# 41 unread matmuls, gathers one product later, and prepared weights at other products, in a conv-attention kernel on eight cores

## The chip, the cores and the metric

The kernel runs on one Trainium2 chip, the same program on each of its 8 cores, one image of the batch per core. The cores share nothing. The metric is device microseconds of the slowest core. The engines are TensorE (PE: matmuls and transposes; PEld is its weight load), VectorE (DVE), ScalarE (ACT), GpSimd (POOL) and SyncE (SP, which issues the DMAs). TensorE's clock has two levels, 1.2 and 2.4 GHz, granted by a throttle; the profile gives the granted share as 0.50 or 1.00.

## The reference, cut to what matters

```
x = x + conv_attn(group_norm(x))        # layer 0
t = tokens(x)
t = t + linear_attn(layer_norm(t))      # layer 1
t = t + ffn8(layer_norm(t))             # both products on values rounded to 8 bits

def conv_attn(x):                       # 3 heads of 32 channels, window 7 x 7
    q, k, v = w_qkv @ x + b_qkv         # 1x1 projection
    a = conv7x7([q * scale, k], w_dm) + b_dm + bias_table   # 49 logits a pixel and head
    a = softmax(a, axis=49)
    out = sum over the 49 window places of v(shifted) * a
    return w_proj @ out + b_proj
```

Each image is 96 x 56 x 56.

## The kernel before, in words

One Python function, `order()` (line 111), writes the order of the work by hand as one list of tuples. Each engine's program runs through that list and takes the entries that it has a function for, so an entry's place sets its place in the queue of every engine that works on it. Engines wait for one another by semaphores only, and each engine runs its own instructions strictly in its order.

**Start.** The image arrives by DMA. TensorE meanwhile runs unread matmuls ("spins", `spin`, line 590): 128 x 512 products of the upper 16 bits of the image's values into a bank that nobody reads. VectorE makes the group norm; TensorE transposes the projection's weights (line 609), VectorE takes their absolute values, TensorE sums them (line 613, waiting for `abs_ok`) for a power-of-two scale, and one spin follows (line 616). Then come the *gathers* of head 0: `raw(h, n)`, n = 0 to 3, is a product of the normalised image with the weights of q and k (line 656), which ScalarE copies, scaled, into `dx` as the six shifted rows that the fast convolution takes (line 865). Before its first gather copy, ScalarE's queue has `taps_first`, a copy of two of seven columns of the convolution's weights into `s_tap` (line 862, `al<-ah` in the profile, since tiles share memory); between its gathers 1 and 2 it has `sum_sq`, a square with a running sum over these weights (line 877); after gather 3 `taps_last`, a second tap copy. VectorE makes the other three columns under the same name `taps_first` (`single`, line 1070). VectorE transforms each gather as it comes (`xfp`, line 1135), takes the scale (`largest`, `scales`, line 1087), and ScalarE can then copy the first transformed weights (`w`, line 865, `wch`).

**Convolution.** The 7 x 7 convolution is a Winograd scheme: for each of three heads, seven products (k = 0 to 6), each of 24 f16 matmuls (the last 12) of 128 x 419, in groups of 12 (`conv`, line 677). The operands of product k of the next head are made while the products of this head run: the head's four gathers `raw`, four transforms `xf` on VectorE, then a high and a low f16 part (`qk`) on ScalarE and GpSimd. Into heads 1 and 2 are woven the four softmax units of the head before: `soft_max` (TensorE transposes the logits, line 717; VectorE takes the maximum and subtracts; ScalarE the exponential, line 959), `soft_exp` (VectorE's sum, reciprocal and product), `probs` (TensorE transposes back, line 730; ScalarE a high part `ah`, line 862; VectorE a low part `al`, line 1272). The dictionaries `early`, `mid` and `late` place other entries around the two groups of a product: in `mid` and `late` stand the gathers of the heads 1 and 2. Gather n of head 2 on TensorE waits for ScalarE's copy of the gather before it, since all use one bank.

**Prepared weights.** `prep(n)`, n = 0 to 10, is one transpose or small product on TensorE (lines 692 to 704) and one ScalarE copy each: 0 the projection's weights, 1 the query's, 2 to 7 the 8-bit layer's, 8 to 10 the three heads' value weights times 0. They stand at the ends of the products (1,1) to (2,4), one at each, and each waits for the copy of the one before.

**Last softmax.** The last head's four softmax units (8 to 11) have no convolution beside them. The first two are taken together, with the first window transposes (`turn`, `windows`, line 749) and three groups of spins, 3 + 6 + 3 (`spin`, into the bank of the prepared weights). The value sums (`value_sum`, line 767), the projection (`project`, line 778) and the last two units follow, then the token layers.

Of the kernel before, what the change touches and what calls it, by code (L numbers as in the profile page):

```python
# [80 lines left out]
STRIPS = 5  # L81
WPART, WFREE = 112, NO * KH * NO // 112
# [28 lines left out]
def order():  # L111

    out = [("taps_first",), ("raw", 0, 0), ("raw", 0, 1), ("sum_sq",), ("raw", 0, 2), ("raw", 0, 3), ("taps_last",),
# [5 lines left out]
            (0, 3): [("raw", 1, 1)], (0, 4): [("raw", 1, 3)], (1, 1): [("xf", 1, 2)], (1, 2): [("raw", 2, 1)],  # L119
            (1, 3): [("raw", 2, 3), ("xf", 1, 3)], (2, 1): [("xf", 2, 2)], (2, 3): [("xf", 2, 3)],  # L120
            (0, 5): [("strip", 2)], (0, 6): [("strip", 3)],
            (2, 6): [("strip", 4)]}
    mid = {(0, 3): [("raw", 1, 0)], (0, 4): [("raw", 1, 2)], (1, 2): [("raw", 2, 0)], (1, 3): [("raw", 2, 2)]}
    prep = 0
    for h in range(NH):
        for k in range(NP):
# [19 lines left out]
            if h == 1 and k == 0:  # L146
                out += [("image_bias",), ("quantise",)]
            elif h and prep < 11:
                out.append(("prep", prep))
                prep += 1  # L150
    out += [("turn", 0), ("windows", 0)]
    out += [("evac", NH - 1, INF)]
    g = UNITS - 4
    out += [("turn", 1), ("turn", 2), ("spin", 3), ("soft_max", g), ("soft_max", g + 1), ("spin", 6), ("soft_exp", g),
            ("soft_exp", g + 1), ("turn", 3), ("spin", 3), ("probs", g), ("windows", 1), ("probs", g + 1),
            ("windows", 2), ("turn", 4), ("windows", 3), ("turn", 5), ("windows", 4), ("windows", 5)]
# [24 lines left out]
def build(nc, x_d, w_qkv, b_qkv, w_dm, b_dm, table, w_proj, b_proj, wqkv1, bqkv1, wff, bff,  # L181
          w1, b1, w2, b2, out_d):
    ctx = ExitStack()
    with ctx:
# [13 lines left out]
        prep_ps = PS[7]  # L198
# [386 lines left out]
        def _(e):  # L585
# [22 lines left out]
            for m in range(2):  # L608
                e.transpose(PS[6 + m][0:C, 0:C], s_qkv[:, m, :], ident[0:C, 0:C]).then_inc(wqk_pe, 1)
            e.wait_ge(abs_ok, 1)  # L610
# [5 lines left out]
            spin(1, tok1_ps)  # L616
# [66 lines left out]
            def prep(n):  # L683

                b = prep_ps
                if n == 0:
                    e.wait_ge(w_in, 16 * NW)
                    e.wait_ge(const_ok, N_CONST)
                else:
                    e.wait_ge(prep_ok, n)  # L690
# [169 lines left out]
        def _(e):  # L860
# [68 lines left out]
            def prep(n):  # L929
                e.wait_ge(prep_pe, n + 1)  # L930
                b = prep_ps
# [90 lines left out]
        def _(e):  # L1022
# [352 lines left out]
            run({"taps_first": single, "largest": largest, "scales": scales, "xfp": first_part, "comb": combine, "w": weights_low, "low": low, "xf": transform, "bias": bias, "quantise": quantise, "qk": qk,  # L1375
# [28 lines left out]
```

## Time and profile before

| | us |
|---|---|
| median of 3 runs | 300.46 (300.02 to 300.63) |
| the profiled execution | 301.09 |
| its span on the slowest core (core 5) | 299.4 |
| spans of the eight cores | 293.4 to 299.4 |
| PE busy on core 5 | 244.5 (82%) |
| DVE busy on core 5 | 215.1 (72%) |
| ACT, POOL busy on core 5 | 134.5 (45%), 70.0 (23%) |

The span runs from a core's first instruction to its last. Busy times are sums over the span; a matmul's end is modelled, so busy times of PE include its pipeline. The rows further down are of three kinds: lines of a timeline (start, duration, engine, line, operation, operands, and in brackets the idle time before with what ended it), sums over stretches, and steps of the chain of work that ended last.

### The profile page before, as it was taken

How to read it: one execution, taken by the hardware profiler on the slowest of the kernel's cores; microseconds unless marked ns; L12 is line 12 of the kernel's file. 1: busy time of each engine (PE TensorE's matmuls, PEld its weight loads, DVE VectorE, ACT ScalarE, POOL GpSimd, SP SyncE). 2: the span in 40 equal slices, each digit the busy share in tenths (PEclk: the TensorE clock that was granted, in tenths of full speed). 3: DMA queues.
4: the chain of work that ended last, by engine and by line, in shares of the span. 5: the costliest groups of instructions: out<-in, count | busy, mean ns of one | idle time of the engine just before them, and what ended most of it. 6: DMA issues, size and time to landing. Idle time of an engine off the chain costs nothing.

```text
span 299.4 us, 5182 instructions; the slowest of 8 cores (293.4 to 299.4 us)
## 1 busy us (share of the span) xinstructions
PE 244.5 (82%) x1931; PEld 162.7 (54%) x1931; DVE 215.1 (72%) x518; ACT 134.5 (45%) x256; POOL 70.0 (23%) x100
## 2 busy tenths in 40 slices
PE   1897789999996997996998598989999847697551
PEld 0333467556663574674765497568888533353320
DVE  2787798756987488868888866487777632678962
ACT  1075224643655333223234555356777310077882
POOL 8502002111321102211130020042222240224442
PEclk9959959999999899799999755699999975759775
DMA  6820000000000000000000000000000000000111
GB/s 158 200 52 2 1 0 2 0 0 2 1 0 0 2 0 2 2 0 0 2 0 0 0 2 3 1 2 2 2 2 4 1 0 2 0 1 23 47 43 49
DMA packets 3680, 4.59 MB, mean 15 GB/s; under 512 B 2246, under 2 KB 3303, under 8 KB 3607
## 3 DMA queue, kind: packets, MB, share of 16 engines
q1 hardware_dynamic: 3656, 4.27, 5.8%
q8 instruction: 15, 0.25, 0.3%
q14 instruction: 9, 0.07, 0.1%
HBM read 3.07 MB, written 1.20 MB: 14 GB/s over the span
## 4 chain that ended last, share of the span: by engine, by line
PE 43%; DVE 34%; issue 8%; ACT 6%; POOL 5%; DMA 2%; POOLq 0%; DVEq 0%; ACTq 0%
PE bank L677 11%; PE bank L749 6%; PE bank L778 6%; PE bank L767 5%; PE bank L656 3%; POOL trs L567 3%; DVE pl L1135 3%; DVE exw L1263 2%; DVE al L1272 2%; PE bank L590 2%; PE bank L638 2%; DVE lg L1097 2%; DMA x<-in_x 2%; DVE gx L1135 2%; DVE tst L1293 2%
## 5 line engine op out<-in xcount | busy, mean ns | idle before, releaser
L677 PE MATMUL bank<-qkh,wch 128*98 128x419 f16 x156 | 56.3, 361 | 2.6 <-DVE wcl L1125 2.1
L677 PE MATMUL bank<-qkl,wch 128*98 128x419 f16 x156 | 55.5, 356 | 0.0
L677 PE MATMUL bank<-qkh,wcl 128*98 128x419 f16 x156 | 55.4, 355 | 0.0
L561 POOL TENSOR_TENSOR qkl<-pl,qkh 128x465 f16<-128x465 f32 x18 | 20.5, 1137 | 108.6 <-ACT qkh L862 108.6
L1277 DVE TENSOR_TENSOR vl<-bank,vh 100x388 f16<-100x388 f32 x49 | 25.0, 557 | 11.6 <-ACT vh L862 11.6
L677 PEld LDWEIGHTS bank<-qkh,wch 128*98 128x98 f16 x156 | 20.2, 129 | 16.6 <-issue 3.8
L959 ACT ACTIVATE ex<-ex,sc 98x392 f32<-98x392 f32 x12 | 7.5, 622 | 43.5 <-DVE ex L1249 43.5
L677 PEld LDWEIGHTS bank<-qkh,wcl 128*98 128x98 f16 x156 | 20.2, 130 | 9.5
L749 PE MATMUL bank<-ident,strip 97*100 97x97 f32 x196 | 24.3, 274 | 1.0 <-DVE vl L1277 1.0
L677 PEld LDWEIGHTS bank<-qkl,wch 128*98 128x98 f16 x156 | 20.3, 130 | 7.6
L862 ACT ACTIVATE vh<-bank 100x388 f16<-100x388 f32 x49 | 21.8, 500 | 1.7 <-PE bank L749 1.2
L749 PEld LDWEIGHTS bank<-ident,strip 97*100 97x100 f32 x196 | 19.7, 144 | 2.2 <-DVE vl L1277 1.6
L767 PE MATMUL bank<-ah,vh 100*128 100x48 f16 x196 | 19.9, 191 | 0.0
L778 PE MATMUL bank<-z_sb,ph 97*96 97x448 f32 x42 | 19.3, 600 | 0.7 <-ACT zx L862 0.7
L862 ACT ACTIVATE qkh<-pl 128x465 f16<-128x465 f32 x21 | 12.2, 583 | 16.4 <-DVE pl L1135 16.4
L767 PE MATMUL bank<-ah,vl 100*128 100x48 f16 x196 | 19.6, 190 | 0.0
L767 PE MATMUL bank<-al,vh 100*128 100x48 f16 x196 | 19.6, 190 | 0.0
L590 PE MATMUL bank<-x 96*128 96x512 bf16 x45 | 13.6, 448 | 6.5 <-DMA x<-in_x 6.5
L767 PEld LDWEIGHTS bank<-ah,vh 100*128 100x128 f16 x196 | 17.8, 102 | 1.5 <-issue 1.5
L767 PEld LDWEIGHTS bank<-al,vh 100*128 100x128 f16 x196 | 17.4, 102 | 2.0 <-issue 2.0
L865 ACT ACTIVATE wch<-bank,wsc 128x392 f16<-128x392 f32 x13 | 7.2, 587 | 24.4 <-PE bank L638 23.2
L767 PEld LDWEIGHTS bank<-ah,vl 100*128 100x128 f16 x196 | 17.1, 101 | 0.0
(192 smaller groups left out, 514.6 us busy)
## 6 DMA issues: line engine op xcount, KB each, us to landing
out<-xo SPq DMA_DIRECT2D x7, 168.0 KB, 2.1
ah<-in_L_conv_w_dm SPq DMA_DIRECT2D x1, 600.2 KB
pl<-in_L_conv_w_dm SPq DMA_DIRECT2D x1, 600.2 KB, 12.4
x<-in_x SPq DMA_DIRECT2D x1, 504.0 KB, 5.6
x<-in_x SPq DMA_DIRECT2D x1, 336.0 KB, 6.5
x<-in_x SPq DMA_DIRECT2D x2, 168.0 KB, 7.8
ws<-in_L_ffn_W SPq DMA_DIRECT2D x2, 144.0 KB
ws<-in_L_conv_w_qkv SPq DMA_DIRECT2D x1, 108.0 KB
```

The source lines that it names most:

```text
L561: e.tensor_tensor(qkl[:, k, :], pl[:, k, :], qkh[:, k, :], ALU.subtract).then_inc(qk_lo, 1)
L567: e.tensor_tensor(trs[:, n % 2, :], trs[:, n % 2, :], mhalf[0:PT, :], ALU.pow).then_inc(trs_ok, 1)
L590: e.matmul(bank[:, 0:512], x1_high[:, 0:128], x1_high[:, 0:512], start=True, stop=True)
L656: last = e.matmul(raw_bank(g)[64 * f:64 * f + 64, 0:(r1 - r0) * WP], wqk[:, h, :], xp_v[:, 2 * r0 + f:2 * r1:2, :], start=True, stop=True)
L677: last = e.matmul(conv_bank(gg), wt[:, weight(k, part), y * 2 * NO:(y + 1) * 2 * NO], rhs, start=(part == 0 and y == 0 and term == 0), sto ...
L749: last = e.transpose(win_ps[q % 3][0:NQ, b * CA:(b + 1) * CA], strip_buf[t % STRIPS][:, o:o + NQ], ident[0:CA, 0:CA])
L767: last = e.matmul(z_ps[zg % 2][:, o:o + NH * T * T], v[:, q % VR, b, :], a[0:NQ, blk, :], start=(n == 0), stop=(n == 2))
L778: last = e.matmul(proj_ps[0:C, 0:CP], ph[:, h, :], zv[:, :, h * T * T:(h + 1) * T * T], start=(h == 0), stop=(h == NH - 1))
L862: return e.activation(out, in_, ACT.Copy)
L959: e.activation(ex[:, g % 2, :, :], ex[:, g % 2, :, :], ACT.Exp, scale=sc[0:HB, lg_back:lg_back + 1]).then_inc(ex_ok, 1)
L1135: e.scalar_tensor_tensor(out, a, by, b, ALU.mult, ALU.add).then_inc(xf_ok, 1)
L1277: e.tensor_tensor(vl[:, q % VR, :, 0:CA], win_v(q), vh[:, q % VR, :, 0:CA], ALU.subtract)\
```

## The change

Four things. In the start, ScalarE's order becomes gather 0, gather 1, `taps_first`, gather 2, `sum_sq`, gather 3, `taps_last` (VectorE's own part is renamed `taps_dve` and keeps its place); three spins are put ahead of the wait for `abs_ok`, and two stand where one stood. The gathers of head 2 move from the products 2 and 3 of head 1 to its products 3 and 4. The prepared weights stand at the eleven products of `PREP_SLOTS`, four of them in head 0 and none after (2,2), and are taken in the order `PREP`, the value weights third to fifth; the semaphore counts follow the place, not the number. At the last softmax the spins become 8 + 8 + 6 and two new groups of 7, ahead of window transposes 4 and behind window transposes 5.

```diff
+PREP = (0, 1, 8, 9, 10, 2, 3, 4, 5, 6, 7)
+PREP_SLOTS = ((0, 1), (0, 2), (0, 3), (0, 4), (1, 1), (1, 2), (1, 3), (1, 4), (2, 0), (2, 1), (2, 2))
...
-    out = [("taps_first",), ("raw", 0, 0), ("raw", 0, 1), ("sum_sq",), ("raw", 0, 2), ("raw", 0, 3), ("taps_last",),
+    out = [("taps_dve",), ("raw", 0, 0), ("raw", 0, 1), ("taps_first",), ("raw", 0, 2), ("sum_sq",), ("raw", 0, 3), ("taps_last",),
...
-            (0, 3): [("raw", 1, 1)], (0, 4): [("raw", 1, 3)], (1, 1): [("xf", 1, 2)], (1, 2): [("raw", 2, 1)],
-            (1, 3): [("raw", 2, 3), ("xf", 1, 3)], (2, 1): [("xf", 2, 2)], (2, 3): [("xf", 2, 3)],
+            (0, 3): [("raw", 1, 1)], (0, 4): [("raw", 1, 3)], (1, 1): [("xf", 1, 2)], (1, 3): [("xf", 1, 3), ("raw", 2, 1)],
+            (1, 4): [("raw", 2, 3)], (2, 1): [("xf", 2, 2)], (2, 3): [("xf", 2, 3)],
...
-    mid = {(0, 3): [("raw", 1, 0)], (0, 4): [("raw", 1, 2)], (1, 2): [("raw", 2, 0)], (1, 3): [("raw", 2, 2)]}
+    mid = {(0, 3): [("raw", 1, 0)], (0, 4): [("raw", 1, 2)], (1, 3): [("raw", 2, 0)], (1, 4): [("raw", 2, 2)]}
...
-            elif h and prep < 11:
+            elif (h, k) in PREP_SLOTS:
                 out.append(("prep", prep))
                 prep += 1
...
-    out += [("turn", 1), ("turn", 2), ("spin", 3), ("soft_max", g), ("soft_max", g + 1), ("spin", 6), ("soft_exp", g),
-            ("soft_exp", g + 1), ("turn", 3), ("spin", 3), ("probs", g), ("windows", 1), ("probs", g + 1),
-            ("windows", 2), ("turn", 4), ("windows", 3), ("turn", 5), ("windows", 4), ("windows", 5)]
+    out += [("turn", 1), ("turn", 2), ("spin", 8), ("soft_max", g), ("soft_max", g + 1), ("spin", 8), ("soft_exp", g),
+            ("soft_exp", g + 1), ("turn", 3), ("spin", 6), ("probs", g), ("windows", 1), ("probs", g + 1),
+            ("windows", 2), ("spin", 7), ("turn", 4), ("windows", 3), ("turn", 5), ("windows", 4), ("spin", 7), ("windows", 5)]
...
+            spin(3, tok1_ps)
             e.wait_ge(abs_ok, 1)
...
             last.then_inc(sum_mm, 1)
-            spin(1, tok1_ps)
+            spin(2, tok1_ps)
```

## Rows read from the trace of the kernel before

**Rows 1.** List of cores: time from first to last instruction, mean granted clock.
```profile
core 1: 298.8 us, clock 0.876
...
core 5: 299.4 us, clock 0.860
```
**Rows 2.** Sums over stretches, core 5, start: length, busy time by engine, granted clock.
```profile
11.00:14.40 3.40, 2.06 (x13) 0.95 (x11) 1.99 (x10) 0.00 (x0) 1.48 (x5) 1.00 0.69 151
14.40:21.20 6.80, 6.80 (x27) 2.73 (x29) 6.17 (x11) 4.28 (x4) 0.00 (x0) 0.50 0.32 67
```
**Rows 3.** Timeline of core 5, gathers of head 0.
```profile
15.86 6.08 PE L656 MATMUL bank<-xp,wqk 97*64 97x496 f32 x16
16.19 1.81 ACT L862 ACTIVATE al<-ah 49x896 f32<-49x896 f32 x1 [14.10 <-DMA ah<-in_L_conv_w_dm]
...
17.89 0.85 ACT L865 ACTIVATE dx<-bank,sc 128x720 f32<-128x720 f32 x1
...
19.48 0.87 ACT L865 ACTIVATE dx<-bank,sc 128x720 f32<-128x720 f32 x1 [0.74 <-PE bank L656]
...
20.24 1.34 ACT L877 ACTIVATE pl<-pl 112x1372 f32<-112x1372 f32 x1
...
25.53 0.52 DVE L1087 TENSOR_SCALAR wsc<-gk,sc 128x7 f32<-128x7 f32 x1
26.09 1.07 ACT L865 ACTIVATE wch<-bank,wsc 128x392 f16<-128x392 f32 x2 [1.28 <-DVE wsc L1087]
```
**Rows 4.** Timeline of core 1, gather products of head 0.
```profile
16.89 6.68 PE L656 MATMUL bank<-xp,wqk 97*64 97x496 f32 x16
```
**Rows 5.** Chain of work that ended last, core 5, heads 0 and 1: start, duration.
```profile
69.35 0.77 ACT dx L865
...
93.71 0.85 ACT dx L865
94.61 1.05 PE bank L656 x4
```
**Rows 6.** Timeline of core 5, ahead of product 3 of head 1.
```profile
95.45 1.04 DVE L1272 TENSOR_TENSOR al<-bank,ah 100x392 f16<-100x392 f32 x2
95.59 0.29 PE L694 MATMUL bank<-ident,wa 97*96 97x97 f32 x1
```
**Rows 7.** Sums over stretches, core 5: ahead of product (1,3) and of head 2.
```profile
91.80:95.70 3.90, 1.10 (x6) 0.31 (x6) 2.96 (x8) 2.52 (x5) 0.59 (x1) 1.00 0.00 0
...
117.50:120.20 2.70, 0.23 (x3) 0.10 (x2) 1.62 (x4) 1.81 (x5) 1.07 (x1) 1.00 0.00 0
```
**Rows 8.** Timeline of core 5: product (1,2)'s second group, head 2's first softmax.
```profile
88.80 0.38 PE L677 MATMUL bank<-qkh,wch 128*98 128x419 f16 x1
...
128.36 0.50 PE L717 MATMUL bank<-ident,lg 98*98 98x98 f32 x4
```
**Rows 9.** The same two on core 1.
```profile
90.63 0.38 PE L677 MATMUL bank<-qkh,wch 128*98 128x419 f16 x1
...
126.86 0.50 PE L717 MATMUL bank<-ident,lg 98*98 98x98 f32 x4
```
**Rows 10.** Timeline of core 5's TensorE at the last softmax.
```profile
162.25 0.85 PE L717 MATMUL bank<-ident,lg 98*98 98x98 f32 x8 [1.34 <-issue]
162.93 1.52 PE L590 MATMUL bank<-x 96*128 96x512 bf16 x6
...
168.41 1.52 PE L730 MATMUL bank<-ident,exw 98*100 98x98 f32 x8 [1.06 <-DVE al L1272]
...
171.59 0.88 PE L749 MATMUL bank<-ident,strip 97*100 97x97 f32 x4 [1.02 <-DVE vl L1277]
```
**Rows 11.** Sums over stretches, core 5, value sums.
```profile
168.00:181.20 13.20, 10.63 (x124) 10.03 (x125) 9.40 (x20) 7.52 (x17) 1.87 (x1) 0.50 0.01 1
181.20:191.90 10.70, 10.67 (x79) 7.50 (x80) 5.57 (x13) 3.25 (x7) 0.00 (x0) 0.50 0.01 2
```
**Rows 12.** The same for core 1, while its clock was full.
```profile
177.20:180.60 3.40, 1.87 (x45) 1.65 (x43) 3.11 (x8) 2.20 (x6) 0.00 (x0) 1.00 0.00 0
```

More of the change, by code:

```diff
@@ L681, in conv, with prep @@
                     last.then_inc(conv_ok, 1)
-            def prep(n):
-                b = prep_ps
-                if n == 0:
+            def prep(p):
+                b, n = prep_ps, PREP[p]
+                if p == 0:
                     e.wait_ge(w_in, 16 * NW)
@@ L689, in prep @@
                 else:
-                    e.wait_ge(prep_ok, n)
+                    e.wait_ge(prep_ok, p)
                 if n == 0:
@@ L927, in image_bias, with prep @@
                 e.activation(x1[:, :], x1[:, :], ACT.Identity, bias=bp[:, 0:1]).then_inc(xb_ok, 1)
-            def prep(n):
-                e.wait_ge(prep_pe, n + 1)
-                b = prep_ps
+            def prep(p):
+                e.wait_ge(prep_pe, p + 1)
+                b, n = prep_ps, PREP[p]
                 if n == 0:
@@ L1373, in ffn_bias @@
                 e.tensor_scalar(y16, y16, b2q[:, 0:1], None, ALU.add).then_inc(y16b_ok, 1)
-            run({"taps_first": single, "largest": largest, "scales": scales, "xfp": first_part, "comb": combine, "w": weights_low, "low": low, "xf": transform, "bias": bias, "quantise": quantise, "qk": qk,
+            run({"taps_dve": single, "largest": largest, "scales": scales, "xfp": first_part, "comb": combine, "w": weights_low, "low": low, "xf": transform, "bias": bias, "quantise": quantise, "qk": qk,
                  "evac": evac, "soft_max": soft_max, "soft_exp": soft_exp, "probs": probs, "windows": windows,
```

## The prediction, made before the result was known

> **What bounds the kernel now.** I read the views in this order. The list of cores first: the eight spans differ by up to 6 us, and two that stand for the rest are core 5, the slowest, and core 1, 0.6 us behind it [rows 1]. What decides is therefore what the change does to whichever core is then last. Next the windows with the granted clock, since the change adds work that nobody reads: the clock sits at one of its two levels, 1.00 (2.4 GHz) or 0.50 (1.2 GHz), and on core 5 it falls at 14.4 us, in the middle of the start [rows 2], and again at 168.0 us, for 24 us [rows 11]. Then the timeline of the projection [rows 3], where ScalarE (ACT) and VectorE (DVE) hand the start on in turn, and the chain of waits, which in head 1 runs through a gather's ScalarE copy back into TensorE [rows 5]. So no one engine is the bound; the end is set by a chain that changes engine, and I cost each part by the wait that it moves.
>
> **The start: tap copy and square behind the gathers, four more spins.** In the kernel before, ScalarE makes the first tap copy (1.81 us) while the first gather product is still being computed, so it costs some 0.2 us: it ends at 18.00 and the first gather copy starts at 17.89 [rows 3]. The square (1.53 us with its read of the accumulator) fits in behind the second gather copy. In the new order ScalarE runs gather 0, gather 1, tap copy, gather 2, square, gather 3. On core 5, if the clock is as before, gather 1's copy still ends at 20.35 (TensorE bounds it, which is why ScalarE idles ahead of it). From there: tap copy to 22.1, gather 2 (about 0.8) to 22.9, square to 24.4, gather 3 to 25.1. VectorE then needs its three operations on gather 3 (about 1.3 us) and the scales (0.65 us): 27.2 where the scale row now ends at 26.05. That is +1.15 us, with the whole start waiting: the weights' copy follows on it within 0.1 us [rows 3].
>
> Two spins in place of one stand directly ahead of the first gather product, and three ahead of the sums of absolute values. Six spins in a row take 1.52 us at full clock, the last one overlapping nothing, so one is 0.23 us, and by the ratio of the levels some 0.43 us at half (an estimate) [rows 10]. The three fill the wait for VectorE's absolute values, all but 0.1 to 0.3 us of it at half clock; the extra one is in the way. Together +0.55. A core whose gather products run at half clock thus starts +1.7 us late.
>
> If the added spins keep the clock full here, the gather products take 0.98 us each instead of 1.5 (16 matmuls in 6.08 us at half [rows 3]; four in 1.05 at full, with the tail, in head 1 [rows 5]). Then gather 0's copy can start when its scale is there (16.9) and gather 1's ends near 18.6, 1.75 earlier; ScalarE's row ends 1.75 earlier less the 1.15 above, so -0.65 us with rounding. Which of the two holds? On core 5 TensorE was busy 2.06 of 3.40 us before the fall [rows 2]; three spins add 0.6, and I think that core would hold. Core 1 was never at full clock there: its gather products take 6.68 us for 16, half-clock pace [rows 4], and nothing added ahead of them is long enough to lift it. Some of eight cores will start cold, and the last core counts, so I take +1.7, with -0.65 as the other end.
>
> **Prepared weights.** Four of eleven transposes or small products move into head 0, at the ends of products 1 to 4. One costs TensorE 0.2 to 0.4 us: 0.29 in the row, less where the next weights load under it [rows 6]. Before products 2 and 3 TensorE waits for VectorE's weights anyway; from there it is the chain up to the copy of head 1's last gather, and two of the four (0.2 + 0.3) lie on it ahead of that copy at 69.35 [rows 5]. ScalarE's copies (0.24 us each) stand behind strips and copies that have slack, so 0. VectorE's next head waits for that gather, so +0.5. Taken out of late head 1 and head 2, where TensorE waits for VectorE's softmax, they give nothing. Bounds 0 and +1.0 (all four).
>
> **Head 2's gathers one product later.** In product 2 of head 1 the second gather on TensorE waits for ScalarE's copy of the first, which stands behind an exponential. TensorE is busy 1.10 of 3.90 us from 91.8 on [rows 7]: it sits to 94.6, runs the gather and a prepared weight, and product 3 starts at 95.7 [rows 5, 6]. All this leaves product 2. Product 3 then starts at 92.05; its second softmax transpose is next late: it needs VectorE's `al` of unit 0, which ends at 96.49 [rows 6] (0.1 earlier now), so TensorE waits from 94.2 to 96.4 instead. Then softmax 2 (96.4), gather 0 (to 98.0), the second group (to 100.1), probabilities (0.8), gather 1 (1.0), a prepared weight: product 4 begins at about 102.0. Its gathers are the moved ones: the last waits some 0.6 us for the copy behind the next exponential, and product 5 starts at 110.5, product 6 at 115.7, head 2 at 117.9 (48 matmuls apart at 0.18 us, probabilities and a weight between). Its softmax after three groups: 124.6, that is 35.8 us after the start of product 2's second group (88.80). Before, core 5 took 39.56 for that, core 1 36.23 [rows 8, 9]: -3.7 and -0.4. The difference between these cores is clock: core 5 fell after the waits at 91.8 and 117.5 [rows 7], core 1 did not. The price is a new wait of 2.2 us at 94.2; where the clock falls behind it, the twelve matmuls there and what follows take about 2 us more. I take -1.5, in between, since the new wait can cost a core what the old one did; bounds -3.7 and +1.6 (core 1's gain with a fall).
>
> **36 spins at the last softmax.** At full clock they fit: 8 end at 161.9, ahead of 162.25, where VectorE's logits release the transposes (the wait of 1.34 us goes); the next 8 and 6 end about where VectorE releases the probabilities' transposes. Of the two groups of 7 the first, 1.6 us, lies in the wait ahead of the last window transpose at 171.59, which VectorE ends [rows 10]. The last stands alone in front of the first value sums and delays them by up to 1.6 us, of which the full clock returns some 0.9 us in the transposes ahead (1.52 to 0.85, and 0.72 to 0.5). Then softmax 10 starts a wait of its own, with nothing added in it. Core 1 shows it: at full clock from 177.2, TensorE was busy 1.87 of 3.40 us and fell again [rows 12]. So I expect a fall near 178 to 181 whatever the spins did, and the stretch from 181.2 to 191.9, in which TensorE is busy 10.67 of 10.70 us at half clock, to stay [rows 11]. Sum +0.2: gains of some 0.2 on cores like 5, a loss of 0.4 on cores like 1. If the clock has fallen before the groups of 7, these take 3 us each: +3.5 as upper bound. Below: with full clock up to 192 TensorE's 10.67 us there would be 5.3, and VectorE has 5.57 us of work in the same stretch, so -5.1 [rows 11].
>
> **Sum.** +1.7 + 0.5 - 1.5 + 0.2 = +0.9 us on the core that is then last. The profiled execution took 301.09 us, 1.69 more than its span; 302.0 after. The runs' median is 0.63 below that execution, so 300.46 + 0.9 = 301.4 us.
>
> **The rivals.** *The start is warm on the late cores too.* -0.65 + 0.5 - 1.5 + 0.2 = -1.45, so 299.0; with core 5's whole gain (-3.7) 296.8. For it: core 5 was busy for more than half of the time before it fell. Against: core 1 [rows 4]. It decides when no core's 16 gather products take over 6 us. *The spins carry full clock through the value sums.* -5.1 on top of the sum: 296.3. For it: the fall at 168.0 has waits of 1.34 and 1.06 us ahead of it, which the spins fill or shorten [rows 10]. Against: core 1's fall [rows 12]. *Gains and losses cancel*, or spins and preparations are all hidden: within 0.6 us of 300.46. *The clock falls ahead of the groups of 7, or behind the new wait, on a late core too*: 303.5.
>
> The Trainium skill (TensorE: Matmul & The Clock Gate, "Why this matters for your kernels") advises to keep TensorE continuously busy to have full clock, and to leave no long idle gap between bursts. By that rule the second rival would be the forecast. The trace agrees only in part: the fall at 168.0 came after waits that were all under 1.4 us.
>
> **How the numbers follow.** No change is 0.2% either way, 0.6 us, about what a measurement of this kernel can tell. Forecast, slower by 0.6 to 2: 0.35; slower still: 0.10; the warm start, 299.0 or less: 0.29; the spins' full clock: 0.07; cancelled: 0.19. So faster 0.36, same 0.19, slower 0.45. The range leaves out a tenth at each end: 297.6 to 303.4; the forecast's own is 300.7 to 302.5.
>
> **What would show it.** In the profile after: the weights' first copy (26.09 now) 1 to 2 us later on cores whose 16 gather products take over 6 us, and earlier where they take about 4; a copy of the gather no longer in the chain at 93.7, and a wait for `al` in front of softmax 2 instead; head 2's first softmax 35.8 us after product 2's second group; granted clock 1.00 through 168 to 172 and 0.50 again from about 180. The prediction is wrong if the weights' copy comes earlier on the last core, if the clock stays at 1.00 between 181 and 192, or if head 1 gets shorter on every core by more than 2 us.

## The result, and the profile after

The changed kernel took 301.99 us (median of 8 runs, 301.32 to 303.23), the kernel before in the same comparison 300.31 (8 runs): ratio 1.0057, 95% interval 1.0039 to 1.0075, so 1.7 us slower. All medians, ranges and ratios here leave out runs in which one die had a lower clock or which took over 1.5% more than the fastest of the same kernel. Each ratio stands with its own 95% interval and can differ a little from the quotient of the two medians. The profiled execution took 301.34 us. The list of its cores (time from first to last instruction, mean granted clock) answers [rows 1]:

```profile
core 0: 297.7 us, clock 0.872
core 1: 299.5 us, clock 0.861
...
core 3: 299.5 us, clock 0.867
...
core 5: 298.8 us, clock 0.860
core 6: 297.1 us, clock 0.872
```

Cores 1, 3 and 5 are the slowest, and they are the three whose 16 gather products of head 0 still ran at half clock (6.2 to 6.5 us). In the other five these products took 3.7 us, 4.5 with a wait of 0.86 us for ScalarE ahead of the last four.

**The start.** Timeline of core 5 after, against [rows 3] (line numbers are 2 or 3 higher than before):

```profile
15.19 6.25 PE L659 MATMUL bank<-xp,wqk 97*64 97x496 f32 x16
...
16.16 1.28 ACT L868 ACT_TABLE_LOAD   x1 [16.16 <-DVE sc L1068]
...
17.45 0.86 ACT L868 ACTIVATE dx<-bank,sc 128x720 f32<-128x720 f32 x1
...
23.48 0.38 PE L666 MATMUL bank<-wmax,ones 112*128 112x1 f32 x2 [1.73 <-ACT pl L880]
...
24.01 1.81 ACT L865 ACTIVATE al<-ah 49x896 f32<-49x896 f32 x1
...
25.34 6.49 PE L592 MATMUL bank<-x 96*128 96x512 bf16 x16
...
25.71 1.14 DVE L1090 TENSOR_SCALAR wsc<-gk,sc 128x7 f32<-128x7 f32 x1
...
25.88 0.94 POOL L534 MEMSET ah<- 49x1024 f32 x1 [0.56 <-ACT al L865]
...
26.88 1.07 ACT L868 ACTIVATE wch<-bank,wsc 128x392 f16<-128x392 f32 x2 [1.06 <-DVE wsc L1090]
```

From the first gather product to the weights' first copy it is 26.88 - 15.19 = 11.69 us; before it was 26.09 - 15.86 = 10.23 [rows 3]. Three things are new: a table load of ScalarE in front of the first gather copy, TensorE waiting 1.73 us for the square, and the 16 spins ahead of the first conv product taking 6.49 us. A fourth is easy to miss: VectorE's row of scales (`wsc`), for which the weights' copy waits, takes 1.14 us where it took 0.52 [rows 3]. It ends at 26.85, GpSimd's memset beside it at 26.82, and that memset waits for `taps_last`, which now ends at 25.82. Before, on core 5:

```profile
25.08 0.94 POOL L532 MEMSET ah<- 49x1024 f32 x1
```

There the memset ended at 26.02 and the scales at 26.05. On all cores of all 14 traced kernels the scales end 0.03 us after this memset, however early they start. So in the new order the weights' copy hangs on ScalarE's second tap copy; no run moved the memset to confirm it.

On core 0 the sums over stretches show why the spins are slow (the last three figures of a row are the granted clock, the DMA share and GB/s), against [rows 2]:

```profile
9.70:20.00 10.30, 8.24 (x49) 3.36 (x47) 8.32 (x20) 3.90 (x4) 2.57 (x8) 1.00 0.56 122
20.00:30.20 10.20, 7.40 (x30) 4.03 (x31) 7.46 (x17) 6.67 (x9) 1.79 (x2) 0.50 0.01 2
```

The clock now holds through the gathers and falls at 20, while TensorE waits for the square.

**The last head's gathers.** Chain of work that ended last, core 1 after, against [rows 5]:

```profile
70.40 0.69 ACT dx L868
...
89.01 1.53 DVE dx L1138
...
95.65 1.25 DVE exw L1266 x2
96.89 0.96 DVE al L1275 x2
97.85 0.14 issue
97.99 0.86 PE bank L720 x4
```

and the timeline of its TensorE, against [rows 6 and 9]:

```profile
89.07 0.34 PE L680 MATMUL bank<-qkh,wch 128*98 128x419 f16 x1
...
97.99 0.86 PE L720 MATMUL bank<-ident,lg 98*98 98x98 f32 x4 [3.75 <-DVE al L1275]
98.78 1.92 PE L659 MATMUL bank<-xp,wqk 97*64 97x496 f32 x4
...
127.91 0.50 PE L720 MATMUL bank<-ident,lg 98*98 98x98 f32 x4
```

ScalarE's gather copy in product 2 (93.71 in [rows 5]) is gone from the chain. From 71 to 97.9 nearly every piece of it is VectorE's (two exponentials of ScalarE stand between), and TensorE waits 3.75 us for `al`. Behind that wait the gather product takes 1.92 us where it took 1.05 [rows 5]: half clock.

**The last softmax and the value sums.** Timeline of core 1's TensorE after, against [rows 10 to 12], and the stretches:

```profile
162.49 0.85 PE L720 MATMUL bank<-ident,lg 98*98 98x98 f32 x8 [0.21 <-issue]
...
168.66 0.85 PE L733 MATMUL bank<-ident,exw 98*100 98x98 f32 x8 [1.06 <-DVE al L1275]
...
178.68 1.55 PE L733 MATMUL bank<-ident,exw 98*100 98x98 f32 x8 [2.04 <-DVE exw L1266]
...
181.50 0.86 PE L720 MATMUL bank<-ident,lg 98*98 98x98 f32 x4 [0.80 <-DVE al L1275]
...
186.59 3.56 PE L781 MATMUL bank<-z_sb,ph 97*96 97x448 f32 x6
```
```profile
144.50:178.60 34.10, 30.18 (x266) 21.12 (x264) 28.19 (x62) 14.62 (x30) 6.19 (x8) 1.00 0.00 1
178.60:188.90 10.30, 9.42 (x72) 7.62 (x73) 6.98 (x16) 4.56 (x10) 0.00 (x0) 0.50 0.00 1
```

The clock holds through the last softmax, and falls behind the wait of 2.04 us for the probabilities of softmax 10.

To compare kernels, I cut each core's timeline, in one execution of each kernel, at the starts of the same instructions and took the median over the eight cores (us). The weights' column is part of the next one; on one core the other columns add up to the time from the first gather product of head 0 to the last instruction. "To head 2" ends at head 2's first softmax, "last product" at that product's end.

| kernel | to weights' copy | to product 1 of head 0 | to head 1 | to head 2 | to last product | to projection 2 | to the end |
|---|---|---|---|---|---|---|---|
| before | 10.22 | 24.32 | 35.74 | 50.46 | 31.96 | 38.47 | 100.77 |
| after | 11.39 | 25.87 | 35.79 | 49.74 | 31.64 | 38.87 | 101.15 |
| only_start | 11.39 | 25.94 | 35.40 | 50.46 | 31.58 | 38.86 | 101.11 |
| only_gathers | 10.23 | 24.52 | 35.82 | 51.08 | 31.73 | 38.86 | 101.16 |
| only_preps | 10.22 | 24.35 | 36.28 | 50.40 | 32.72 | 38.06 | 100.81 |
| only_seam | 10.23 | 24.36 | 35.91 | 49.65 | 32.28 | 38.91 | 100.73 |
| order_only | 11.68 | 25.93 | 35.39 | 51.85 | 30.87 | 38.60 | 100.77 |
| spins_only | 10.22 | 24.27 | 36.07 | 48.83 | 31.96 | 38.09 | 100.73 |
| start_prime | 10.10 | 25.15 | 35.39 | 51.94 | 30.87 | 37.20 | 100.94 |
| start_few | 11.54 | 26.68 | 35.07 | 50.46 | 33.09 | 38.09 | 100.72 |
| gathers_fill | 10.22 | 24.38 | 35.92 | 48.19 | 31.57 | 38.85 | 100.92 |
| hold_values | 10.22 | 24.34 | 35.96 | 48.82 | 31.94 | 36.27 | 100.74 |
| fill_heads | 10.23 | 23.78 | 38.77 | 48.83 | 30.86 | 38.07 | 100.73 |
| best | 10.22 | 24.25 | 36.11 | 48.19 | 30.87 | 36.46 | 100.86 |

One column shows how far the clock alone moves an unchanged stretch. "To head 2" has the same instructions in before, only_start, order_only, spins_only, start_prime, start_few, only_seam and hold_values, and goes from 48.8 to 52.2 over their cores, by how often the clock falls in it (on before's core 1 not at all, on core 5 twice). Differences of a median by a whole such step are not the edit's. The same holds for other columns: "to head 1" goes from 34.9 to 36.4 over the cores of the six kernels that leave the start and head 0 as they were, and "to projection 2" from 35.2 to 39.4 over those of the ten with the last softmax and the value sums as before.

### The profile page after: what moved, and what is told of

Same layout as the page of the kernel before. It is cut to its first block, busy times and chain, and to the rows that moved or that the text cites. A ratio compares the mean times of both kernels' runs of the same rounds, so it can differ in the third digit from the quotient of the medians.

```text
span 299.5 us, 5238 instructions; the slowest of 8 cores (297.1 to 299.5 us)
## 1 busy us (share of the span) xinstructions
PE 250.5 (84%) x1959; PEld 162.4 (54%) x1959; DVE 215.4 (72%) x518; ACT 134.4 (45%) x256; POOL 69.0 (23%) x100
## 4 chain that ended last, share of the span: by engine, by line
PE 47%; DVE 32%; issue 8%; ACT 5%; POOL 5%; DMA 2%; POOLq 0%; DVEq 0%; ACTq 0%
PE bank L680 11%; PE bank L592 6%; PE bank L752 6%; PE bank L781 6%; PE bank L770 5%; PE bank L659 3%; POOL trs L569 3%; DVE pl L1138 3%; DVE al L1275 2%; DVE exw L1266 2%; DVE rx L1138 2%; DVE tst L1296 2%; DVE mx L1249 2%; PE bank L641 2%; PE bank L733 2%
## 5 line engine op out<-in xcount | busy, mean ns | idle before, releaser
L563 POOL TENSOR_TENSOR qkl<-pl,qkh 128x465 f16<-128x465 f32 x18 | 19.5, 1082 | 108.8 <-ACT qkh L865 108.8
L1280 DVE TENSOR_TENSOR vl<-bank,vh 100x388 f16<-100x388 f32 x49 | 25.2, 558 | 11.7 <-ACT vh L865 11.5
L592 PE MATMUL bank<-x 96*128 96x512 bf16 x73 | 24.3, 488 | 5.5 <-DMA x<-in_x 5.5
L680 PEld LDWEIGHTS bank<-qkh,wch 128*98 128x98 f16 x156 | 20.2, 130 | 12.9 <-issue 4.2
L752 PE MATMUL bank<-ident,strip 97*100 97x97 f32 x196 | 23.2, 269 | 0.0
L781 PE MATMUL bank<-z_sb,ph 97*96 97x448 f32 x42 | 18.5, 580 | 0.7 <-ACT zx L865 0.7
L865 ACT ACTIVATE qkh<-pl 128x465 f16<-128x465 f32 x21 | 12.3, 584 | 14.9 <-DVE pl L1138 14.9
L770 PE MATMUL bank<-ah,vh 100*128 100x48 f16 x196 | 18.7, 187 | 0.0
L770 PE MATMUL bank<-ah,vl 100*128 100x48 f16 x196 | 18.5, 186 | 0.0
L770 PE MATMUL bank<-al,vh 100*128 100x48 f16 x196 | 18.5, 186 | 0.0
L770 PEld LDWEIGHTS bank<-ah,vh 100*128 100x128 f16 x196 | 16.7, 98 | 1.4 <-issue 1.3
L770 PEld LDWEIGHTS bank<-al,vh 100*128 100x128 f16 x196 | 16.3, 98 | 1.8 <-issue 1.7
L1275 DVE TENSOR_TENSOR al<-bank,ah 100x392 f16<-100x392 f32 x24 | 12.5, 559 | 6.5 <-ACT ah L865 6.2
## 6 DMA issues: line engine op xcount, KB each, us to landing
out<-xo SPq DMA_DIRECT2D x7, 168.0 KB, 2.1
x<-in_x SPq DMA_DIRECT2D x2, 168.0 KB, 6.0
```

The source lines that it names most:

```text
L563: e.tensor_tensor(qkl[:, k, :], pl[:, k, :], qkh[:, k, :], ALU.subtract).then_inc(qk_lo, 1)
L592: e.matmul(bank[:, 0:512], x1_high[:, 0:128], x1_high[:, 0:512], start=True, stop=True)
L680: last = e.matmul(conv_bank(gg), wt[:, weight(k, part), y * 2 * NO:(y + 1) * 2 * NO], rhs, start=(part == 0 and y == 0 and term == 0), sto ...
L752: last = e.transpose(win_ps[q % 3][0:NQ, b * CA:(b + 1) * CA], strip_buf[t % STRIPS][:, o:o + NQ], ident[0:CA, 0:CA])
L770: last = e.matmul(z_ps[zg % 2][:, o:o + NH * T * T], v[:, q % VR, b, :], a[0:NQ, blk, :], start=(n == 0), stop=(n == 2))
L781: last = e.matmul(proj_ps[0:C, 0:CP], ph[:, h, :], zv[:, :, h * T * T:(h + 1) * T * T], start=(h == 0), stop=(h == NH - 1))
```

## The experiments

### Each part alone

**only_start**: ScalarE's order and the four added spins.

```diff
-    out = [("taps_first",), ("raw", 0, 0), ("raw", 0, 1), ("sum_sq",), ("raw", 0, 2), ...
+    out = [("taps_dve",), ("raw", 0, 0), ("raw", 0, 1), ("taps_first",), ("raw", 0, 2), ("sum_sq",), ...
...
+            spin(3, tok1_ps)
...
-            spin(1, tok1_ps)
+            spin(2, tok1_ps)
```


> The kernel before with the start alone changed: ScalarE's order gather 0, gather 1, tap copy, gather 2, square, gather 3, and the spins 3 + 2. Theory: the start is what the change lost; +1.2 to +2.2 us (ratio 1.004 to 1.007), with the first weights' copy about 1 us later and head 0 reached later; the clock falls at about 20 us while TensorE waits for the square. Rival A (the gathers' new wait in head 1 is the loss): within 0.5 us of before. Rival B (the last softmax's spins are the loss): within 0.5 us of before.

Measured: 302.46 us against 300.61, ratio 1.0053 (1.0030 to 1.0076). The start alone is as slow as the whole change.

**only_gathers**: the gathers of head 2 one product later.

```diff
-            ... (1, 2): [("raw", 2, 1)], (1, 3): [("raw", 2, 3), ("xf", 1, 3)], ...
+            ... (1, 3): [("xf", 1, 3), ("raw", 2, 1)], (1, 4): [("raw", 2, 3)], ...
...
-    mid = {... (1, 2): [("raw", 2, 0)], (1, 3): [("raw", 2, 2)]}
+    mid = {... (1, 3): [("raw", 2, 0)], (1, 4): [("raw", 2, 2)]}
```


> The kernel before with head 2's gathers one product later and nothing else. Theory: -0.4 to -2 us (ratio 0.993 to 0.999), the wait for a gather's copy replaced by one for the low probabilities ahead of softmax 2. Rival A: +0.5 us or more (1.002 and up), because the clock falls behind the new wait on every core.

Measured: 301.10, ratio 1.0018 (0.9993 to 1.0042). No gain that can be measured, and no loss either; "to head 2" is 0.62 us longer.

**only_preps**: the prepared weights at other products.

```diff
-            elif h and prep < 11:
+            elif (h, k) in PREP_SLOTS:
...
```


> The kernel before with the prepared weights at the other products and nothing else. Theory: +0.5 us (1.000 to 1.003), since two of the four that move into head 0 stand ahead of head 1's last gather. Rival: -0.5 us or less, because the places freed in head 2 counted.

Measured: 301.85, ratio 1.0028 (1.0002 to 1.0054). The stretch "to head 1", into which four preparations moved, is 0.54 us longer in the median, less than that stretch differs between cores without any edit (34.9 to 36.4).

**only_seam**: the spins at the last softmax, 8, 8, 6, 7 and 7 in place of 3, 6 and 3.

```diff
-    out += [... ("spin", 3), ("soft_max", g), ("soft_max", g + 1), ("spin", 6), ...
+    out += [... ("spin", 8), ("soft_max", g), ("soft_max", g + 1), ("spin", 8), ...
```


> The kernel before with 36 spins for 12 at the last softmax and nothing else. Theory: within 0.5 us of before (0.999 to 1.002): full clock through the softmax, given back by the seven spins ahead of the first value sums, and a fall of the clock near the wait of softmax 10. Rival A: faster by over 1 us, because full clock lasts into the value sums. Rival B: slower by over 1 us, because the two groups of seven stand in the way.

Measured: 300.89, ratio 1.0004 (0.9982 to 1.0026). No change that can be measured.

The four parts alone add up to 3.1 us, together they cost 1.7. Most of the difference is in "to head 2": 51.08 with the gathers alone, 49.74 with all parts. With the gathers alone TensorE waits 4.09 us for `al` and the clock then stays at 0.50 for 6.8 us on every core; in the whole change it waits 3.75 us and six of eight cores have half clock for 3.4 us.

### What makes the start late

**order_only**: ScalarE's order without the spins.

```diff
-    out = [("taps_first",), ("raw", 0, 0), ("raw", 0, 1), ("sum_sq",), ("raw", 0, 2), ...
+    out = [("taps_dve",), ("raw", 0, 0), ("raw", 0, 1), ("taps_first",), ("raw", 0, 2), ("sum_sq",), ...
```


> Only ScalarE's new order at the start (gather copies 0 and 1, then the tap copy, gather 2, square, gather 3); no added spins. Theory A (the order is what costs the start): ScalarE's table load of 1.28 us, which ran at 0.80 us before, comes directly ahead of the first gather copy, and the square ends 1 to 1.5 us later; the weights' first copy comes 1.0 to 1.8 us later on the median core, ratio 1.004 to 1.006. Rival B (the spins are what costs: they bring an early fall of the clock and then run at half clock ahead of the first conv product): here the gather products run as before, the table load is hidden behind the first of them on the cores at half clock, and the ratio is 1.000 to 1.002.

Measured: 302.22 against 300.52, ratio 1.0057 (1.0037 to 1.0077). Theory A: the order is the whole of the loss, 25.93 us to product 1 of head 0 without the spins and 25.94 with them.

**spins_only**: the four spins without the order.

```diff
+            spin(3, tok1_ps)
...
-            spin(1, tok1_ps)
+            spin(2, tok1_ps)
```


> Only the spins at the start (three ahead of the sums of absolute values, two in place of one behind them); ScalarE's order as before, its table load early. Theory A (the order costs): the gather products run at full clock, 4.0 us instead of 5.5, the copies come up to 1 us earlier, ratio 0.996 to 0.999. Rival B (the spins cost): the clock falls at about 20 us, the 16 spins ahead of the first conv product take 6 us instead of 3.8 and the first conv product starts 1.5 to 2.5 us later on the median core, ratio 1.003 to 1.006.

Measured: 301.30, ratio 1.0023 (0.9990 to 1.0055), runs from 299.05 to 303.25. Neither theory's number: the stretch to product 1 is 24.27 us against 24.32. The spins keep the clock full through the gathers on three cores of eight only. On three of the other five, as before, it falls ahead of them, on two it is not yet full, and on all five it is full behind them (from 22 us); with ScalarE's old order TensorE does not wait for the square there, and the 16 spins run at full clock. TensorE's timeline on core 1, one of the three:

```profile
16.26 6.21 PE L657 MATMUL bank<-xp,wqk 97*64 97x496 f32 x16
...
24.06 3.77 PE L590 MATMUL bank<-x 96*128 96x512 bf16 x16
```

**start_prime**: order, spins, and an activation of one element as ScalarE's first, which brings the table load forward.

```diff
+            e.wait_ge(const_ok, N_CONST_GN)
+            copy(prime[:, :], gmat[0:1, 0:1])
```


> Order and spins of the new start, and one activation of a single element as ScalarE's first, behind one early wait, so that the table load comes early and not ahead of the first gather copy. If the table load is on the path, the first gather copy starts about 0.9 to 1.3 us earlier than with the new start alone (16.1 to 16.5 on core 0 instead of 17.4 to 18.1), the weights' first copy up to 1 us earlier, and the ratio falls from 1.005 to 1.002 to 1.003. If it is hidden by the square behind it or by the spins at half clock ahead of the first conv product, the ratio stays at 1.004 to 1.006.

Measured: 301.91, ratio 1.0056 (1.0038 to 1.0075). Timelines of ScalarE and TensorE on core 1, at full clock:

```profile
0.79 1.28 ACT L864 ACT_TABLE_LOAD   x1 [0.79 <-PEq L1396]
...
14.82 3.44 PE L658 MATMUL bank<-xp,wqk 97*64 97x496 f32 x16
16.11 1.62 ACT L867 ACTIVATE dx<-bank,sc 128x720 f32<-128x720 f32 x2 [13.67 <-DVE sc L1069]
...
21.52 0.58 PE L665 MATMUL bank<-wmax,ones 112*128 112x1 f32 x2 [2.95 <-ACT pl L879]
...
23.91 6.84 PE L591 MATMUL bank<-x 96*128 96x512 bf16 x16
24.91 1.07 ACT L867 ACTIVATE wch<-bank,wsc 128x392 f16<-128x392 f32 x2 [1.06 <-DVE wsc L1091]
```

On the five cores at full clock the weights' copy comes 10.1 us after the first gather product, 1.3 us earlier than in only_start (11.38): the table load was on their path, ahead of everything that ScalarE does up to the second tap copy. On the three at half clock it stays at 11.70, since their second gather copy waits for TensorE with or without the load (3.6 us after the first gather product), and the load is hidden. These three, with spans of 299.3 to 299.6 us, set the time; the other five end at 294.6 to 295.6. Only some 0.8 us of that distance come from the start (25.9 us to product 1 against 25.1 on four of the five); the rest lies in later first gathers and in the stretch to projection 2. So both expectations hold, each on its own cores. The row of 2.95 us also shows what the full clock leads to: TensorE is through early, waits for the square, the clock falls, and the 16 spins take 6.84 us instead of 3.77. The first conv product starts 5.7 us after the weights' copy instead of 3.35.

The Trainium skill (ScalarE: Activation LUTs, "What ACT_TABLE_LOAD costs") gives about 1283 ns for a table load and some 1380 ns more for a drain at every switch. The trace agrees on the first (1.28 us). The second it cannot test: this is the kernel's only load, with nothing ahead of it on ScalarE, and the gather copy of the changed kernel's core 5 starts 0.01 us behind it (16.16 + 1.28, 17.45).

**start_few**: only_start with 8 spins ahead of the first conv product instead of 16.

```diff
-    out += [("w", ZERO), ("spin_raw", 16), ("qk", 0, 0), ...
+    out += [("w", ZERO), ("spin_raw", 8), ("qk", 0, 0), ...
```


> Order and spins of the new start, but 8 spins instead of 16 ahead of the first conv product. If the spins at half clock delay that product (they end 1.5 us behind the weights), it starts 1.5 to 2 us earlier than with 16 (median near 30.2 instead of 31.9) and the ratio falls from 1.005 to 1.000 to 1.002. Rival: the 16 spins are what brings the clock back at 30 to 32 us; with 8 it returns later, the first products run at half clock for longer, and by the third gather product nothing is gained, ratio 1.004 to 1.007.

Measured: 302.97, ratio 1.0088 (1.0071 to 1.0105): the rival. Behind the weights' copy the first conv product does come 1.6 us earlier, but the clock comes back later (one stretch of core 5):

```profile
27.20:37.40 10.20, 8.67 (x28) 3.92 (x27) 6.67 (x12) 2.75 (x4) 1.64 (x2) 0.50 0.01 2
```

and product 1 starts 26.68 us after the first gather, 0.74 later than with 16. The 16 spins at half clock are not the loss; they are what ends the half clock.

### What the gathers and the seam could bring

**gathers_fill**: only_gathers with 15 spins in the new wait ahead of softmax 2.

```diff
+            if (h, k) == (1, 3):
+                out.append(("fill_raw", 15, 8))
             if h and 1 <= k < 5:
                 out.append(("soft_max", 4 * h - 5 + k))
...
+            def fill_raw(count, ready):
+                e.wait_ge(raw_ok, ready)
+                spin(count, raw_ps[0])
```


> Only the last head's gathers one product later, with 15 unread matmuls in the new wait for al ahead of softmax 2 (4.1 us of idle TensorE in that edit alone). Theory A (the edit frees the wait for the gather's copy, and the fall of the clock behind its new wait takes that gain back): the fall at 95 to 102 us goes, the stretch from product 2's second group to head 2's first softmax gets 1 to 2 us shorter on every core (35 instead of 36 to 37), ratio 0.994 to 0.998. Rival B (the chain through the gathers is as long in either place, clock or not, because VectorE is behind): the clock holds and the stretch stays within 0.5 us, ratio 0.999 to 1.003.

Measured: 298.43 against 300.16, ratio 0.9939 (0.9921 to 0.9957). Theory A. TensorE's timeline on core 3:

```profile
92.53 3.54 PE L592 MATMUL bank<-x 96*128 96x512 bf16 x15
96.79 0.52 PE L729 MATMUL bank<-ident,lg 98*98 98x98 f32 x4 [0.72 <-DVE al L1284]
97.24 1.05 PE L668 MATMUL bank<-xp,wqk 97*64 97x496 f32 x4
```

Softmax 2 comes as late after head 1's start as without the spins (20.8 us in both), but the products behind it run at full clock: "to head 2" is 48.19 us on every core, within 0.02, against 51.08. Of the 2.3 us below before's median only 0.63 are the moved gathers', since before's own cores without a fall have 48.82; the rest is the clock that the spins hold. fill_heads below, which leaves the gathers in place and fills the old wait in product 2, confirms the split with 48.83.

**hold_values**: the spins of the seam, and 12 more in the waits of the first value sums.

```diff
-ONCE = {... 2: [("probs", UNITS - 2)], 3: [("soft_max", UNITS - 1)], ...
+ONCE = {... 2: [("spin_z", 8), ("probs", UNITS - 2)], 3: [("spin_z", 4), ("soft_max", UNITS - 1)], ...
...
+            def spin_z(count):
+                conv_released(e, NP * NH - 1)
+                spin(count, proj_ps)
```


> The 36 spins at the last softmax, and 12 more: 8 in the wait ahead of the probabilities of unit 10 (2.0 us idle) and 4 ahead of softmax 11 (0.8 to 1.1 us idle). Theory A (the fall at 176 to 180 comes from these waits): granted clock 1.00 up to 190, the first projection's 6 matmuls take about 2.2 us instead of 4.5, and the stretch from the end of the last product to the second projection gets 2 to 4 us shorter, ratio 0.988 to 0.994. Rival B (other engines bound the value sums): the clock holds and the stretch gets less than 1 us shorter, ratio 0.997 to 1.001. Rival C (the clock falls a few us later all the same): 1.000 to 1.004.

Measured: ratio 0.9898 (0.9864 to 0.9933), but from only the three fastest of six runs (296.14 to 298.10 us, against 300.16). The other three took 300.77 to 301.79: in each of them one core ended 2.5 to 3.0 us after the next, and no die had a lower clock. None of these was traced; a late core that was (core 1 of only_gathers) had started its first gather product at 17.8 us, 2.4 after the median. So how much shorter the time gets is not settled by this comparison, and I take the size from the profile: "to projection 2" is 36.27 us (35.4 to 37.1 over the cores) instead of 38.91 with the seam's spins alone (38.4 to 39.4), 2.6 less. Core 6, timeline of TensorE and stretches:

```profile
174.96 1.96 PE L590 MATMUL bank<-x 96*128 96x512 bf16 x8
...
177.15 0.88 PE L735 MATMUL bank<-ident,exw 98*100 98x98 f32 x8 [0.22 <-DVE exw L1268]
...
178.18 1.06 PE L590 MATMUL bank<-x 96*128 96x512 bf16 x4
...
182.86 1.01 PE L754 MATMUL bank<-ident,strip 97*100 97x97 f32 x8 [1.26 <-DVE vl L1282]
```
```profile
171.80:183.70 11.90, 10.21 (x169) 7.86 (x168) 7.57 (x16) 6.56 (x16) 1.88 (x1) 1.00 0.01 2
183.70:187.20 3.50, 3.50 (x7) 1.38 (x6) 2.29 (x7) 0.70 (x2) 0.00 (x0) 0.51 0.00 0
```

The wait of 2.04 us is down to 0.22, and half clock lasts 3.5 us where it lasted 10.3; on four other cores there is none ahead of the second projection. Theory A, with a new wait of 1.26 us for VectorE in place of part of the gain.

The prediction weighed the Trainium skill's advice to keep TensorE busy (TensorE: Matmul & The Clock Gate, "Why this matters for your kernels") against the fall at 168.0 us, behind waits under 1.4 us. The runs agree in part again: the change filled waits up to 173 us and left the next two, the clock fell there, and with these filled it stayed or came back sooner. But the wait of 1.26 us (at 182.86 on core 6) was left on every core, and on four of them no fall came behind it.

**fill_heads**: before, with 10, 11, 9 and 11 spins in four long waits of the heads.

```diff
+            if (h, k) == (0, 0):
+                out.append(("fill_prep", 10, 0))
...
-            (1, 2): [("raw", 2, 1)],
+            (1, 2): [("fill_prep", 11, 1), ("raw", 2, 1)],
...
+                if (h, k) == (1, 6):
+                    out.append(("fill_raw", 9, 12))
...
+            if (h, k) == (2, 2):
+                out.append(("fill_raw", 11, 12))
```


> The kernel before with 41 unread matmuls in four long waits of the heads, nothing else moved: 10 ahead of the second transposed weights of head 0 (2.6 us idle, the clock falls behind it for 3.4 to 7 us), 11 ahead of the gather in product 2 of head 1 (2.8 us), 9 in the last product of head 1 (2.46 us) and 11 ahead of softmax 5 in head 2 (2.88 us). Theory A (each fall costs TensorE time on the path that sets the end): the four falls go, the first head gets 1 to 2.3 us shorter and the other two 1 us each, ratio 0.986 to 0.992. Rival B (VectorE and ScalarE set the pace of the heads): the falls go and the time stays within 0.3%.

Measured: 299.25 against 300.16, ratio 0.9967 (0.9949 to 0.9985). Theory A in heads 1 and 2, where the three falls go (48.83 and 30.86 us on every core, within 0.02); the opposite in head 0, where "to product 1" is 0.5 us shorter and "to head 1" 3.0 us longer. TensorE's timeline and stretches on core 0:

```profile
35.88 2.42 PE L596 MATMUL bank<-x 96*128 96x512 bf16 x10
38.64 1.20 PE L654 MATMUL bank<-ident,ah 49*128 49x49 f32 x16 [0.34 <-DVE ah L1113]
...
52.64 1.73 PE L654 MATMUL bank<-ident,ah 49*128 49x49 f32 x16 [2.87 <-DVE ah L1113]
```
```profile
22.20:53.00 30.80, 25.25 (x173) 16.18 (x172) 26.60 (x43) 11.65 (x18) 3.19 (x3) 1.00 0.01 1
53.00:59.80 6.80, 6.80 (x30) 3.80 (x28) 4.34 (x10) 3.81 (x5) 1.56 (x1) 0.50 0.00 0
```

At full clock TensorE gets to the next weights early and waits 2.87 us for VectorE there; then the clock falls at 53.0, in a stretch where TensorE never stops. In before the fall came between 36 and 48 us and cost less: "to head 1" is 35.0 us on the cores where it lasted 3.4 us, and 35.7 to 36.4 where it lasted 6.8.

**best**: the gathers and the seam's spins of the change, the spins of gathers_fill and hold_values, and 11 ahead of softmax 5; the start, the preparations and head 0 as before.

```diff
...
+            if (h, k) == (1, 3):
+                out.append(("fill_raw", 15, 8))
+            if (h, k) == (2, 2):
+                out.append(("fill_raw", 11, 12))
...
```


> The kernel before with what helped, and without the new start and the moved preparations: the gathers one product later with 15 unread matmuls in their new wait, 11 ahead of softmax 5 in head 2, the 36 at the last softmax and the 12 in the waits of the first value sums. Theory A (the stages add up, since each hands on to the next): the two kernels alone stood at 0.9939 and 0.9898, together 0.984, and the wait of 2.88 us ahead of softmax 5 gives back another 0.5 to 1.5 us: ratio 0.978 to 0.984, about 294.5 us; clock 1.00 from 45 to 180 us. Rival B (VectorE becomes the bound, so that a gain in one stage is waited off in the next, as 10 unread matmuls in head 0 did): the stretch of the heads or of the value sums is longer than in the kernel that had it alone, ratio 0.987 to 0.991.

Measured: 295.77 us (294.62 to 295.93) against 300.43, ratio 0.9835 (0.9812 to 0.9858), 5.0 us faster than before by the ratio (4.7 by the medians) and faster than the changed kernel. Theory A, near the upper end: "to head 2", "to last product" and "to projection 2" are about as short as in the kernels that had these edits alone (48.19, 30.87 and 36.46 against 48.19, 30.86 and 36.27). The long stretch on core 7, one of its two slowest:

```profile
46.50:189.90 143.40, 135.35 (x1003) 89.82 (x1002) 114.71 (x216) 64.55 (x122) 24.50 (x24) 1.00 0.00 1
```

## Why the prediction was right, and where its steps were not

**The total.** Forecast 301.4 with its own range of 300.7 to 302.5, measured 301.99; the sum was +0.9 us, measured +1.7. The start, its largest term, held in total, and only because two errors of half a microsecond cancel, which is luck. The prepared weights and the seam held. The gathers were forecast as the only real gain, and that gain was too large. In the stretches of the whole change against before: +1.55 to product 1, +0.05 to head 1, -0.72 to head 2, -0.32 to the last product, +0.40 to projection 2 and +0.38 to the end (medians, which need not add up to the time of the slowest core).

**The start, +1.7: measured +1.55 to product 1 of head 0.** The order was put at +1.15 and the spins at +0.55. order_only and spins_only give +1.61 and -0.05. On cores at half clock the new order costs 1.47 us at the weights' copy, and the spins ahead of the first gather product cost nothing that shows. The path of the +1.15 was ScalarE's row and then VectorE's transform and scales. On it VectorE starts the scales 0.85 us later after the first gather product (10.52 us against 9.67, core 5); the other 0.62 us are the scales drawn out beside the memset (1.14 us instead of 0.52), which the sum does not have. (Its own numbers also give 27.05 where it has 27.2, and -0.60 where it has -0.65.) That a core at half clock decides was right: cores 1, 3 and 5 were last. Core 5, of which the prediction thought that it would hold its clock, was among them; the clock fell there at 14.1 us. The other end, -0.65 on cores with a full clock, was wrong: those gather products did take 4.5 us, but the weights' copy came 11.38 us after the first of them. The step left out is the table load. The tap copy was ScalarE's first activation, behind one wait, and the load ran long before it (timeline of ScalarE, core 5 before):

```profile
0.80 1.28 ACT L862 ACT_TABLE_LOAD   x1 [0.80 <-PEq L1392]
```

In the new order the first activation is the first gather copy, behind two waits, and the load ran only when the scale was there. With the load moved forward (start_prime) VectorE starts the scales 0.54 us earlier than before (9.13 us against 9.67 after the first gather product), close to the forecast, but they end with the memset and the copy comes at 10.09, only 0.13 us earlier. Also not foreseen was the fall behind the wait for the square, which gives back what the full clock had won.

**Prepared weights, +0.5: measured 35.79 - 35.40 = +0.39 "to head 1"** on top of the new start (35.7 to 35.8 us on every core against 35.3 to 35.4), and +0.54 in only_preps, where the clock moves the stretch as well. The size fits two of four on the path; which two, no run shows. The rest of only_preps' +0.8 us lies in head 2 (31.96 to 32.72), a stretch whose falls also move where nothing was changed.

**The gathers, -1.5: measured +0.5 (interval -0.2 to +1.3) alone, -0.7 "to head 2" in the whole change.** This is the term that was off. The prediction said 35.8 us from the second group of product 2 to head 2's first softmax; on core 1 it was 127.91 - 89.07 = 38.84, and 37.85 in the median. It put `al` of unit 0 at 7.6 us after that group (96.4 - 88.80), but counted from head 1's start the group itself starts 0.7 us earlier (1.1 in only_gathers) when the first gather leaves product 2, and VectorE does not: in the chain VectorE works almost without a break from the last gather copy of head 1 to `al`. So softmax 2 comes 8.92 us after the group; the wait is 3.75 us, not 2.2. Counted from head 1's start, softmax 2 moves from 21.6 (core 1 before) to 20.8 us, and that is all that the edit can bring. (The forecast was 12.6 + 7.6 = 20.2.) Without a fall the forecast of the path was good: 12.6 us from head 1's start to the group on core 5 before (76.21 to 88.80), and 35.8, make 48.4, and with the wait filled it is 48.19. What failed is the weight given to the fall behind the new wait. The prediction priced it at some 2 us and charged only part of it, as if some cores would be spared; it came on all eight, and takes 51.08 - 48.19 = 2.9 us with the gathers alone and about 49.74 - 48.19 = 1.6 in the whole change, against 0.63 that the move saves at full clock.

**The seam, +0.2: measured +0.1** (ratio 1.0004, within the noise), and "to projection 2" +0.4, less than that stretch moves with the clock alone. Right in its mechanism too: clock 1.00 through the last softmax, 0.50 from 176 to 179 us on, behind the wait that core 1 showed [rows 12]. The bound of -5.1 for a clock that holds was too far: hold_values gets 2.6, and TensorE next waits for VectorE there (1.26 us at 182.86).

**The rivals.** The warm clock came true on five cores; they were late all the same, by the table load and the memset, and the three others came last. The spins' full clock through the value sums needed 12 spins that the change does not have. A fall ahead of the groups of 7 did not happen; the fall behind the new wait did, on every core, and is part of the measured time.

**What stays open.** Why three cores of eight are at half clock in the gathers was not tried. In the changed kernel these three were at full clock from 10.6 to 11.5 us and lost it at 14.1 to 14.9; the other five had it from 9.1 to 10.3 on and kept it up to 19.4 us or later. In start_prime they are the cores whose gather products began last (16.0 to 16.1 us against 14.2 to 15.3), in the changed kernel that is less clear (15.2 to 16.2 against 14.2 to 15.4).

## What to carry to other kernels

Before moving work out of a wait, follow the chain of the engine that ends the next one: where VectorE runs without a break, TensorE only waits later and longer. In these runs unread matmuls paid where the clock then held through a stretch in which TensorE is busy (heads 1 and 2, the first projection: 5.0 us for 62 more of them with the moved gathers), and cost where the fall only moved to such a stretch (head 0: 3.0 us to head 1). When ScalarE's first activation changes, look where its table load lands, and when a copy moves, look at every engine that waits for it, not only at the next one in the chain that you followed.

## What the runs showed of the hardware

- ScalarE's table load (1.28 us) ran at 0.80 us where the first activation had one wait, and at 15.5 to 17.1 us in the changed kernel, where it had two: on the path of the cores at full clock, whose weights' copy came 1.3 us earlier with the load at 0.79 us (start_prime).
- VectorE's row of scales ended 0.03 us after GpSimd's memset beside it on all 112 traced cores; the memset always took 0.94 us, the scales 0.52 to 1.15.
- The clock fell behind waits of TensorE of 1.73 (the square, core 5), 2.04 (the probabilities) and 3.75 us (`al`), and not at these places where unread matmuls left 0.22 of the second (hold_values) and 0.72 of the third (gathers_fill).
- Halving the unread matmuls after a fall delayed the return of the full clock: with 16 (only_start) it was back at 29 to 32 us on every core, with 8 (start_few) at 33 to 37.
